# Mixture-of-experts layer: expert outputs scattered by row to a table by choice and token, and one shared chunk moved ahead of the experts

## The chip, the core and the metric

The kernel runs on one core of one Trainium2 chip. The metric is the device time of one execution in microseconds, median of several. TensorE (PE) does the matmuls, VectorE (DVE), ScalarE (ACT) and GpSimd (POOL) the work beside them; SyncE (SP) issues the plain DMAs, POOL the indirect ones.

## What is computed

The reference has two layers on 8 batches of 256 tokens of width 256: cross attention over 77 context rows and a gated feed-forward part in each. The first layer's feed-forward part has a fixed expert per block of tokens. The second layer's is a mixture of experts, and only that is touched in its data flow:

```python
logits = h @ Wr
top_vals, top_idx = jax.lax.top_k(logits, TOP_K)
gates = jax.nn.softmax(top_vals, axis=-1)
...
pos = jnp.sum(jnp.cumsum(onehot, axis=0) * onehot, axis=-1) - 1
keep = pos < CAPACITY
...
xe = jnp.zeros((E_ROUTED, CAPACITY, D), h.dtype).at[idx, pos_c].set(h[tok], mode='drop')
...
ye = jnp.einsum('ecf,efd->ecd', jax.nn.silu(a) * b, W2)
out_slots = ye[jnp.clip(idx, 0, E_ROUTED - 1), jnp.clip(pos_c, 0, CAPACITY - 1)]
out_slots = out_slots * (gat * keep.astype(gat.dtype))[:, None]
routed = jnp.zeros((Tn, D), h.dtype).at[tok].add(out_slots)
shared = jax.nn.silu(h @ W1s) * (h @ W3s) @ W2s
out = routed + SHARED_SCALE * shared
```

Each of 2048 tokens chooses two of seven experts with 732 slots each (F = 1024), and a shared expert takes all tokens. Everything is float32; a product is made of three float32r matmuls, from a high and a low part of each operand.

## The kernel before

The program is written by hand, engine by engine, with semaphores. Its parts in order are the first attention (to about 190 us), the first feed-forward layer (to 290), the second attention (to 485), and then the mixture.

Tokens lie in 16 tiles of 128 rows (T), two to a batch; the residual `xs` holds them all. The shared expert works on four chunks of 512 tokens: for each, eight hidden blocks f (gate and up matmuls on PE, SiLU on ACT, product and low part on DVE), then four "downs" j into two PSUM buffers `bank_p`, each added to the residual by DVE (`shared_add`, L1371). A routed expert works on its 732 slots in two halves of 366 (`expert` on each engine), with six downs of 122 rows, which DVE copies to `y_out` (L1411).

The order of the mixture before: chunk 0 is mixed into the end of the attention and the routing. DVE makes slot numbers (`routing_slots`, L1462). POOL then scatters the tokens' rows from `yh` to the table of slots `xe` in memory, 32 indirect DMAs of 128 rows (L1751). PE, ACT and DVE do chunk 1 meanwhile (`shared(1)`). SP waits for the whole scatter and loads expert 0's slots into `xe_in` (`load_slots`, L412); PE transposes them (`slots_t`, L723, transposes at L731). Then the seven experts run, the first and the last written out, the others in a loop. SP stores each expert's outputs to the table `ye` by slot (`store_outputs`, L416). After the last store POOL gathers, for each tile and each of the two choices, 128 rows by slot number (L1759), and PE does chunks 2 and 3 beside it. DVE adds the gathered rows with their weights (`add_routed`, L1531), one tile t at a time, between the hidden blocks and shared adds of these chunks; SP stores `xs` in five pieces.

In the first attention SP also clears `xe` from a zeroed `yh` (`zero_slots`, L297), one eighth per batch.

Of the kernel before, what the change touches and what calls it, by code (L numbers as in the profile page):

```python
# [25 lines left out]
P = 128  # L26
# [14 lines left out]
SLOTS = E1 * CAP  # L41
TT, TR = 6, CAP // 6
# [6 lines left out]
def flamingo_program(nc, x, ctx_t, attn_w, rows, cols, gates, router_w, w_first, w_second, xe, ye, v_d, out):  # L49
    with ExitStack() as scope:  # L50
# [14 lines left out]

        xs = sb("residual", [P, T, D])
# [6 lines left out]
        yh = sb("yh", [P, B, HALVES * D])  # L73
# [14 lines left out]
        base_e = sb("base_e", [P, E1])  # L88
        phase = place[0]
# [73 lines left out]
        slot_get = sb("slot_get", [P, 2 * T], I32)  # L163
# [3 lines left out]
        yh_rows = yh[:].rearrange("p b n -> p (b n)")  # L167
        xe_in = yh_rows[0:TR, 0:TT * D].rearrange("p (j n) -> p j n", j=TT)
        y_out = yh_rows[0:TR, TT * D:2 * TT * D].rearrange("p (j n) -> p j n", j=TT)
        assert max(end_late, end_ffn) <= nc.sbuf_usable_end, (end_late, end_ffn, nc.sbuf_usable_end)  # L170

        def yg(k, t):

            if k == 1:
                return yh_rows[:, t * D:(t + 1) * D]
            n = B * S // 2 // D
            half = (act_hi, act_lo)[t // (KT * n)]
            return half[:, t // n % KT, t % n * D:(t % n + 1) * D].bitcast(F32)
# [37 lines left out]
        ys_psum, ys_done = sem("ys_psum"), sem("ys_done")  # L216
        xe_load, xet_psum, xe_hi_done, xe_ready = sem("xe_load"), sem("xet_psum"), sem("xe_hi_done"), sem("xe_ready")
# [20 lines left out]
        EARLY = SHARED_CHUNKS // 2  # L238
# [4 lines left out]
        STREAM = E1 + 2  # L243

        assert SLOTS * D % (P * B) == 0 and SLOTS * D // P // B <= B * HALVES * D
# [26 lines left out]
        def _(sp):  # L272
# [86 lines left out]
            def place_outputs(e):  # L359
# [3 lines left out]
                for j in range(P // C0):  # L363
                    sp.dma_start(yh[i * C0:(i + 1) * C0, j::P // C0, part * D:(part + 1) * D],
                                 y0_rows[j * C0:(j + 1) * C0, e % 2, :, :]).then_inc(y0_moved, 16)
# [60 lines left out]
            sp.wait_ge(xet_psum, 4)  # L426
# [1404 lines left out]
```

## Time and profile before

| what | us |
|---|---|
| median of 3 runs | 1002.83 (1002.78 to 1004.04) |
| the profiled execution | 1006.52 |
| its span in the profile | 1004.8 |
| PE busy | 898.2 (89%) |
| DVE busy | 642.2 (64%) |
| ACT busy | 429.7 (43%) |
| POOL busy | 389.7 (39%) |

The span goes from the first to the last instruction recorded. Times in the trace count from its start. A busy PE does not mean a PE at its peak, and the mean over the span hides stages with different limits: PE shows 90% or more in the slices of the experts and 70 to 80% in many of the attention. In a timeline row the first number is the start, the second the time to the end of the last instruction of the row; brackets hold the engine's idle time just before and what ended it. Busy shares don't tell what a wait is worth; the chain of waits and the timelines do.

### The profile page before, as it was taken

How to read it: one execution, taken by the hardware profiler on the slowest of the kernel's cores; microseconds unless marked ns; L12 is line 12 of the kernel's file. 1: busy time of each engine (PE TensorE's matmuls, PEld its weight loads, DVE VectorE, ACT ScalarE, POOL GpSimd, SP SyncE). 2: the span in 40 equal slices, each digit the busy share in tenths (PEclk: the TensorE clock that was granted, in tenths of full speed). 3: DMA queues.
4: the chain of work that ended last, by engine and by line, in shares of the span. 5: the costliest groups of instructions: out<-in, count | busy, mean ns of one | idle time of the engine just before them, and what ended most of it. 6: DMA issues, size and time to landing. Idle time of an engine off the chain costs nothing.

```text
span 1004.8 us, 17237 instructions
## 1 busy us (share of the span) xinstructions
PE 898.2 (89%) x5464; PEld 801.1 (80%) x5464; DVE 642.2 (64%) x1268; ACT 429.7 (43%) x936; POOL 389.7 (39%) x383
## 2 busy tenths in 40 slices
PE   5898887899977888888899199999999999999997
PEld 3666666799965666667688199999999999999887
DVE  3899997455458999995855055555555555554555
ACT  2444554477654443445223053535353535343411
POOL 4666775477747766664567000000000000000173
PEclk9899999899989999999999599999999999999999
DMA  5421113267540000002111241313232313131143
GB/s 194 132 71 37 37 63 96 65 208 215 173 136 11 12 10 16 10 8 65 63 64 66 74 120 64 125 62 120 65 118 66 118 66 118 41 114 43 46 121 116
DMA packets 77104, 84.16 MB, mean 84 GB/s; under 512 B 34350, under 2 KB 49906, under 8 KB 76932
## 3 DMA queue, kind: packets, MB, share of 16 engines
q1 hardware_dynamic: 73988, 76.14, 24.4%
q0 software_dynamic: 3072, 7.46, 2.4%
q8 instruction: 24, 0.39, 0.2%
q14 instruction: 20, 0.16, 0.1%
HBM read 64.57 MB, written 18.10 MB: 82 GB/s over the span
## 4 chain that ended last, share of the span: by engine, by line
PE 53%; DVE 24%; issue 8%; POOL 7%; DMA 5%; ACT 2%; DVEq 1%; POOLq 0%; SPq 0%; ACTq 0%
PE score L250 9%; PE score L249 9%; PE score L251 9%; DVE total L1161 6%; PE bank_p L249 5%; PE bank_p L251 5%; PE bank_p L250 5%; DVE xn L1116 5%; DVE mx L1152 4%; POOL slots_in L1751 3%; DMA yh<-slots_in 2%; PE bank L516 2%; DVE prob L1156 2%; DVE stats L1091 2%; DMA slots_out<-yh 2%
## 5 line engine op out<-in xcount | busy, mean ns | idle before, releaser
L961 ACT ACTIVATE silu<-score 128x366 f32<-128x366 f32 (+1 forms) x144 | 72.6, 504 | 281.3 <-PE score L251 281.2
L1759 POOL DMA_INDIRECT act_hi<-slots_out,slot_get x8 | 8.1, 1007 | 397.9 <-DMA slots_out<-yh 395.8
L1292 DVE TENSOR_TENSOR prod<-silu,score 128x366 f32<-128x366 f32 (+1 forms) x144 | 81.9, 569 | 108.6 <-ACT silu L961 108.5
L250 PE MATMUL score<-xe_lo,w_hi 128*128 128x366 f32 x448 | 148.7, 332 | 0.0
L249 PE MATMUL score<-xe_hi,w_hi 128*128 128x366 f32 x448 | 148.6, 332 | 0.0
L251 PE MATMUL score<-xe_hi,w_lo 128*128 128x366 f32 x448 | 147.3, 329 | 0.0
L249 PE MATMUL bank_p<-w_hi,hid_hi 128*122 128x256 f32 (+1 forms) x464 | 131.8, 284 | 2.6 <-DVE residual L1374 1.3
L250 PE MATMUL bank_p<-w_lo,hid_hi 128*122 128x256 f32 (+1 forms) x464 | 130.3, 281 | 0.0
L251 PE MATMUL bank_p<-w_hi,hid_lo 128*122 128x256 f32 (+1 forms) x464 | 130.0, 280 | 0.0
L1610 POOL TENSOR_TENSOR prob<-prob,recip 128x616 f32<-128x616 f32 x64 | 96.6, 1512 | 65.5 <-DVE recip L1163 65.4
L841 ACT ACTIVATE prob<-prob 128x616 f32<-128x616 f32 x64 | 45.9, 717 | 120.6 <-DVE prob L1156 120.5
L1620 POOL TENSOR_TENSOR w_lo<-raw,w_hi 128x512 fp32r<-128x512 f32 x62 | 81.9, 1352 | 25.8 <-ACT w_hi L802 23.4
L249 PE MATMUL score<-act_hi,w_hi 128*128 128x512 f32 (+2 forms) x256 | 88.0, 344 | 3.2 <-DVE prod L1292 3.2
L249 PEld LDWEIGHTS bank_p<-w_hi,hid_hi 128*122 128x122 f32 (+1 forms) x464 | 85.5, 184 | 4.0 <-DVE residual L1374 1.5
L497 PE MATMUL score<-kb,q_t 128*128 (+2 forms) x256 | 84.7, 457 | 3.1 <-ACT q_t L835 2.7
L251 PE MATMUL score<-act_hi,w_lo 128*128 128x512 f32 (+2 forms) x256 | 87.0, 340 | 0.0
L250 PE MATMUL score<-act_lo,w_hi 128*128 128x512 f32 (+2 forms) x256 | 86.7, 339 | 0.0
L251 PEld LDWEIGHTS bank_p<-w_hi,hid_lo 128*122 128x122 f32 (+1 forms) x464 | 85.8, 185 | 0.0
L250 PEld LDWEIGHTS bank_p<-w_lo,hid_hi 128*122 128x122 f32 (+1 forms) x464 | 85.7, 185 | 0.1
L249 PEld LDWEIGHTS score<-xe_hi,w_hi 128*128 128x128 f32 x448 | 84.8, 189 | 0.0
L250 PEld LDWEIGHTS score<-xe_lo,w_hi 128*128 128x128 f32 x448 | 84.7, 189 | 0.0
L251 PEld LDWEIGHTS score<-xe_hi,w_lo 128*128 128x128 f32 x448 | 84.5, 189 | 0.0
(170 smaller groups left out, 2039.1 us busy)
## 6 DMA issues: line engine op xcount, KB each, us to landing
raw<-w_second_d SPq DMA_DIRECT2D x108, 256.0 KB, 5.7
raw<-w_first_d SPq DMA_DIRECT2D x72, 256.0 KB, 3.4
slots_in<-yh SPq DMA_DIRECT2D x8, 640.5 KB, 3.1
yh<-slots_in SPq DMA_DIRECT2D x7, 732.0 KB
slots_out<-yh SPq DMA_DIRECT2D x7, 732.0 KB
v_blk<-values SPq DMA_DIRECT2D x256, 5.0 KB, 1.9
wa<-attn_w_d SPq DMA_DIRECT2D x8, 256.0 KB, 3.9
residual<-x_d SPq DMA_DIRECT2D x1, 1792.0 KB, 9.0
```

The lines of the kernel that those rows point to most:

```text
L249: nc.tensor.matmul(o, a_hi, b_hi, start=start, stop=False)
L250: nc.tensor.matmul(o, a_hi, b_lo, start=False, stop=False)
L251: return nc.tensor.matmul(o, a_lo, b_hi, start=False, stop=stop)
L497: last = nc.tensor.matmul(score[u % 2][:, c:c + w], q_t[:, dt, qt * P:(qt + 1) * P], kb[:, b % 2, dt, c:c + w], start=True, stop=True)
L841: nc.scalar.activation(pv, pv, ACT.Exp).then_inc(exp_done, 1)
L961: nc.scalar.activation(silu[0:rows_n, buf, 0:width], src, ACT.Silu).then_inc(silu_done, 1)
L1116: last = nc.vector.tensor_scalar(dst[:, h, :], src(h), m[:, h, 0:1], r[:, h:h + 1], ALU.subtract, ALU.mult)
L1152: nc.vector.tensor_reduce(mx[:, u], of_heads(score[u % 2]), AX_X, ALU.max).then_inc(max_done, 1)
L1161: nc.vector.tensor_reduce(total[:, u], of_heads(prob[u]), AX_X, ALU.add).then_inc(sum_done, 1)
L1292: nc.vector.tensor_tensor(prod[0:rows_n, buf, 0:width], silu[0:rows_n, buf, 0:width], up, ALU.mult).then_inc(gu_free, 1)
L1610: nc.gpsimd.tensor_tensor(by_row(prob[u]), by_row(prob[u]), recip[:, u].unsqueeze(1).to_broadcast([P, KV, HT]), ALU.mult).then_inc(norm_do ...
L1620: return nc.gpsimd.tensor_tensor(w_lo[:, at, :], raw[:, slot_f, :], w_hi[:, at, :].bitcast(F32), ALU.subtract)
```

## The change

1. A row of `yh` gets a 257th element: the token's number in a table of 2 x 2048 rows by choice and token, less 8192 (the "home"). It is written by POOL after the zeroing, and again for the second choice between the two halves of the scatter. The table of slots gets rows of 257 elements (`slot_rows`) and 6144 rows, cleared as before; the table of outputs is cleared too.
2. When an expert's slots are loaded, DVE turns the 257th elements into row numbers (`slots_home`); an empty slot gets 8192, which is out of bounds and skipped.
3. POOL scatters each expert's six blocks of output rows to the table by choice and token as soon as they are copied: 42 indirect DMAs. SP's stores and the 32 gathers go; SP loads the finished table with eight plain DMAs of 128 x 4 x 256 elements.
4. Chunk 2 joins chunk 1 ahead of the experts, in one loop on PE; only chunk 3 is left behind them. DVE adds tiles 0 to 3 within blocks 4 to 7 of chunk 3, and tiles 4 to 12 ahead of its first shared add.
5. On PE all seven experts run in one loop; so the last one also loads, transposes and splits an eighth, empty expert's slots.

The core of the diff:

```diff
+ROW = D + 1
+XE_ROWS = 6144
+NOWHERE = 8192
...
+        xe = nc.dram_tensor("slot_rows", [XE_ROWS, ROW], F32, kind="Internal").ap()
...
-        yh = sb("yh", [P, B, HALVES * D])
+        yh = sb("yh", [P, T, ROW])
...
-        xe_in = yh_rows[0:TR, 0:TT * D].rearrange("p (j n) -> p j n", j=TT)
-        y_out = yh_rows[0:TR, TT * D:2 * TT * D].rearrange("p (j n) -> p j n", j=TT)
+        yh_rows = yh[:].rearrange("p t n -> p (t n)")
+        xe_in = yh_rows[0:TR, 0:TT * ROW].rearrange("p (j n) -> p j n", j=TT)
+        y_out = yh_rows[:, TT * ROW:TT * (ROW + D)].rearrange("p (j n) -> p j n", j=TT)
...
+        def yg4(k, q):
+
+            if k == 1:
+                return yh_rows[:, 4 * q * D:4 * (q + 1) * D].rearrange("p (t d) -> p t d", d=D)
+            return (act_hi, act_lo)[q // KT][:, q % KT, 0:4 * D].bitcast(F32).rearrange("p (t d) -> p t d", d=D)
...
-        EARLY = SHARED_CHUNKS // 2
+        EARLY = SHARED_CHUNKS - 1
...
-            zero_w = SLOTS * D // P // B
+            zero_w = XE_ROWS * ROW // P // B
+            zero_ye_at = ye[0:2 * T * P, :].rearrange("s d -> (s d)").rearrange("(p n) -> p n", p=P)
+            zero_ye_w = 2 * T * D // B
 
             def zero_slots(b):
                 sp.dma_start(zero_at[:, bass.ds(b * zero_w, zero_w)], yh_rows[:, 0:zero_w]).then_inc(zero_out, 16)
+                sp.dma_start(zero_ye_at[:, bass.ds(b * zero_ye_w, zero_ye_w)], yh_rows[:, 0:zero_ye_w]).then_inc(zero_out, 16)
...
-            def store_outputs(e):
-                sp.wait_ge(yr_copied, TT * e + TT)
-                rows_e = ye[bass.ds(e * CAP, CAP), :] if not isinstance(e, int) else ye[e * CAP:(e + 1) * CAP, :]
-                sp.dma_start(rows_e.rearrange("(j p) d -> p j d", p=TR), y_out).then_inc(y_stored, 16)
...
+            sp.wait_ge(home_ready, 1)
             load_slots(1)
...
+                    sp.wait_ge(home_ready, e + 2)
                     load_slots(e + 2)
-                store_outputs(e)
-
-            with sp.Fori(0, E1 - 2) as e:
+
+            with sp.Fori(0, E1 - 1) as e:
                 expert_loads(e, True)
-            expert_loads(E1 - 2, False)
             expert_loads(E1 - 1, False)
+
+            sp.wait_ge(xet_psum, 4 * (E1 + 1))
+            sp.wait_ge(home_ready, E1 + 1)
+            sp.wait_ge(y_stored, 16 * TT * E1)
+            ye_rows = ye[0:2 * T * P, :].rearrange("(k t p) d -> p k t d", k=2, p=P)
+            for q in range(4):
+                for k in range(2):
+                    sp.dma_start(yg4(k, q), ye_rows[:, k, 4 * q:4 * q + 4, :]).then_inc(gathered[q], 16)
...
-            shared(1)
+            with pe.Fori(1, EARLY) as c:
+                shared(c)
 
             slots_t(0, 0)
             slots_t(0, 1)
             pe.wait_ge(ys_done, 4 * EARLY)
-            expert(0, False)
-            with pe.Fori(1, E1 - 1) as e:
-                expert(e, False)
-            expert(E1 - 1, True)
+            with pe.Fori(0, E1) as e:
+                expert(e)
 
             shared_weights(STREAM - 1)
-            shared(2)
-            shared(3)
+            shared(EARLY)
...
+            def slots_home(e):
+
+                dve.wait_ge(xe_load, 16 * (e + 1))
+                one = home_of[0:TR, bass.ds(e, 1), :].rearrange("p a j -> p (a j)")
+                nc.vector.tensor_scalar(one, xe_in[:, :, D], float(NOWHERE), None, ALU.add).then_inc(home_ready, 1)
...
+                slots_home(e + 1)
                 for j in range(TT):
                     dve.wait_ge(yr_psum, TT * e + j + 1)
                     if j == 0 and not (isinstance(e, int) and e == 0):
-                        dve.wait_ge(y_stored, 16 * e)
-                    nc.vector.tensor_copy(y_out[:, j, :], bank_p[j % 2][0:TR, 0:D]).then_inc(yr_copied, 1)
+                        dve.wait_ge(y_stored, 16 * TT * e)
+                    nc.vector.tensor_copy(y_out[0:TR, j, :], bank_p[j % 2][0:TR, 0:D]).then_inc(yr_copied, 1)
...
+            slots_home(0)
+            expert(0)
+            with dve.Fori(1, E1) as e:
+                expert(e)
...
-            shared_add(EARLY, 0)
-            dve.wait_ge(ys_done, 4)
-            for j in range(1, 4):
-                shared_add(EARLY, j)
-                if j == 1:
-                    dve.wait_ge(gathered[0], 16 * 8)
-                for t in ((0,), (1,), (2, 3))[j - 1]:
+                if f >= 4:
+                    t = f - 4
+                    if t == 0:
+                        dve.wait_ge(gathered[0], 16 * 2)
                     add_routed(t)
-            dve.wait_ge(ys_done, 4 * (EARLY + 1))
-
-            for f in range(FT):
-                shared_hidden(EARLY + 1, f)
-                t = 4 + f
-                if t < 10:
-                    if t % 4 == 0:
-                        dve.wait_ge(gathered[t // 4], 16 * 8)
-                    add_routed(t)
-
-            for j, tiles in enumerate(((10, 11, 12), (13,), (14,), (15,))):
+
+            for j, tiles in enumerate((tuple(range(4, 13)), (13,), (14,), (15,))):
                 for t in tiles:
                     if t % 4 == 0:
-                        dve.wait_ge(gathered[t // 4], 16 * 8)
+                        dve.wait_ge(gathered[t // 4], 16 * 2)
                     add_routed(t)
                 dve.wait_ge(final, 13 + j)
-                shared_add(EARLY + 1, j)
+                shared_add(EARLY, j)
...
+            nc.gpsimd.iota(home[:], [[T * P, 2], [P, T]], base=-NOWHERE, channel_multiplier=1).then_inc(home_kept, 1)
+            nc.gpsimd.iota(home_of[:], [[0, E1 + 1], [0, TT]], base=NOWHERE, channel_multiplier=0).then_inc(home_kept, 1)
             pool.wait_ge(masked, 4)
             attention(0)
+            pool.wait_ge(zero_out, 16 * 2 * B)
+            pool.wait_ge(home_kept, 2)
+            nc.gpsimd.tensor_copy(yh[:, :, D], home[:, 0, :]).then_inc(home_next, 1)
...
+            pool.wait_ge(home_next, 1)
             for k in range(2 * T):
                 t = k % T
+                if k == T:
+                    pool.wait_ge(scattered, 16 * T)
+                    nc.gpsimd.tensor_copy(yh[:, :, D], home[:, 1, :]).then_inc(home_next, 1)
+                    pool.wait_ge(home_next, 2)
                 nc.gpsimd.indirect_dma_start(
                     out=xe, out_offset=bass.IndirectOffsetOnAxis(ap=slot_put[:, k:k + 1], axis=0),
-                    in_=yh[:, t // HALVES, t % HALVES * D:(t % HALVES + 1) * D], in_offset=None,
+                    in_=yh[:, t, :], in_offset=None,
                     bounds_check=SLOTS - 1, oob_is_err=False).then_inc(scattered, 16)
-            pool.wait_ge(slots_ready, 1)
-            pool.wait_ge(y_stored, 16 * E1)
-            for t in range(T):
-                for k in range(2):
+
+            for e in range(E1):
+                pool.wait_ge(home_ready, e + 1)
+                for j in range(TT):
+                    pool.wait_ge(yr_copied, YR_FREE + TT * e + j + 1)
                     nc.gpsimd.indirect_dma_start(
-                        out=yg(k, t), out_offset=None, in_=ye,
-                        in_offset=bass.IndirectOffsetOnAxis(ap=slot_get[:, k * T + t:k * T + t + 1], axis=0),
-                        bounds_check=SLOTS - 1, oob_is_err=False).then_inc(gathered[t // 4], 16)
+                        out=ye, out_offset=bass.IndirectOffsetOnAxis(ap=home_of[:, e, j:j + 1], axis=0),
+                        in_=y_out[:, j, :], in_offset=None,
+                        bounds_check=2 * T * P - 1, oob_is_err=False).then_inc(y_stored, 16)
```

How this moves the instructions:

On POOL, from the last low parts of shared chunk 0 on, the program stood so before (`slots_in` is the table of slots in memory, `slots_out` the table of expert outputs, `yh` the SBUF tile that holds the tokens' rows and later the gathered rows):

```order
L1616 TENSOR_TENSOR act_lo<-stage,act_hi 128x2x256
L1702 TENSOR_TENSOR hid_lo<-prod,hid_hi 128x512 x5
L1751 DMA slots_in<-yh,slot_put 5124x256 x32
L1759 DMA act_hi<-slots_out,slot_get 128x256
L1759 DMA yh<-slots_out,slot_get 128x256
```

and now:

```order
L1619 TENSOR_TENSOR act_lo<-stage,act_hi 128x2x256
L1705 TENSOR_TENSOR hid_lo<-prod,hid_hi 128x512 x5
L1763 DMA slot_rows<-yh,slot_put 6144x257 x16
L1761 CAST yh<-home 128x16
L1763 DMA slot_rows<-yh,slot_put 6144x257 x16
L1772 DMA slots_out<-yh,home_of 5124x256 x42
L53 UNCONDITIONAL_BRANCH
```

The 32 gathers (the two rows of L1759 alternate 16 times) are gone; a cast of the home column stands between two halves of the scatter, and 42 scatters of expert outputs follow it directly.

On SP, at the end of the loop over experts, before:

```order
L438 REGISTER_ALU
L438 COMPARE_AND_BRANCH
L410 DMA raw<-w_second_d 128x512 x8
L402 DMA raw<-w_second_d 128x512 x4
L419 DMA slots_out<-yh 122x6x256
L410 DMA raw<-w_second_d 128x512 x8
L402 DMA raw<-w_second_d 128x512 x4
```

and now:

```order
L445 REGISTER_ALU
L445 COMPARE_AND_BRANCH
L421 DMA raw<-w_second_d 128x512 x8
L413 DMA raw<-w_second_d 128x512 x4
L455 DMA act_hi<-slots_out 128x4x256
L455 DMA yh<-slots_out 128x4x256
```

Both stores of outputs after the loop are gone, and the loads of the table `slots_out` (the last two rows, four times in all) stand behind the last weights.

## Rows read from the trace of the kernel before

**Rows 1.** The page: the profiled execution.

```profile
span 1004.8 us, 17237 instructions
```

**Rows 2.** The chain of waits around the slots (start, us, engine, line).

```profile
552.19 2.25 DMA slots_in<-yh,slot_put
554.45 19.59 DMA yh<-slots_in
```

**Rows 3.** PE's timeline: the first slots' transposes (start, us; idle before, releaser).

```profile
574.08 1.48 PE L731 MATMUL bank<-ident,yh 122*128 122x122 f32 x6 [22.14 <-DMA yh<-slots_in]
```

**Rows 4.** POOL's timeline: first and last of 32 scatters.

```profile
510.82 1.23 POOL L1751 DMA_INDIRECT slots_in<-yh,slot_put  x1 [1.97 <-DVE slot_put L1478]
...
552.19 0.97 POOL L1751 DMA_INDIRECT slots_in<-yh,slot_put  x1 [0.30 <-issue]
```

**Rows 5.** DVE's timeline: last adds of chunks 0 and 1, first product after.

```profile
518.08 0.48 DVE L1374 SCALAR_TENSOR_TENSOR residual<-bank_p,tanh_gate,residual 128x256 f32<-128x256 f32 x1 [2.35 <-PE bank_p L251]
...
551.98 0.48 DVE L1374 SCALAR_TENSOR_TENSOR residual<-bank_p,tanh_gate,residual 128x256 f32<-128x256 f32 x1 [2.35 <-PE bank_p L251]
...
581.00 0.54 DVE L1292 TENSOR_TENSOR prod<-silu,score 128x366 f32<-128x366 f32 x1 [2.28 <-ACT silu L961]
```

**Rows 6.** Windows: stretch and length, busy of each engine, PEclk, DMA share, GB/s.

```profile
556.00:564.00 8.00, 0.00 (x0) 0.00 (x0) 0.00 (x0) 0.00 (x0) 0.00 (x0) 0.50 0.13 46
487.20:490.20 3.00, 3.00 (x9) 2.32 (x8) 1.44 (x2) 0.47 (x1) 2.64 (x3) 0.50 0.83 253
581.00:930.00 349.00, 349.00 (x2407) 348.66 (x2406) 188.36 (x373) 149.88 (x331) 0.00 (x0) 1.00 0.28 89
953.00:960.00 7.00, 6.82 (x57) 6.52 (x56) 2.84 (x5) 1.01 (x2) 5.48 (x6) 1.00 0.33 97
968.00:972.00 4.00, 4.00 (x20) 3.27 (x18) 0.53 (x2) 1.12 (x2) 3.08 (x4) 1.00 0.65 205
```

**Rows 7.** SP's queue: stores of the last three experts' outputs.

```profile
831.38 0.28 SPq L419 DMA_DIRECT2D slots_out<-yh  x1
...
881.69 0.28 SPq L419 DMA_DIRECT2D slots_out<-yh  x1
...
930.93 0.28 SPq L419 DMA_DIRECT2D slots_out<-yh  x1
```

**Rows 8.** DVE's timeline from the last expert copy to the end.

```profile
930.48 0.42 DVE L1411 COPY yh<-bank_p 122x256 f32<-122x256 f32 x1 [2.42 <-PE bank_p L251]
...
944.72 0.69 DVE L1292 TENSOR_TENSOR prod<-silu,score 128x512 f32<-128x512 f32 x1 [0.83 <-ACT silu L961]
...
953.49 1.49 DVE L1300 TENSOR_TENSOR hid_lo<-prod,hid_hi 128x512 fp32r<-128x512 f32 x2
...
958.61 0.48 DVE L1374 SCALAR_TENSOR_TENSOR residual<-bank_p,tanh_gate,residual 128x256 f32<-128x256 f32 x1 [2.43 <-PE bank_p L251]
...
991.18 0.48 DVE L1535 SCALAR_TENSOR_TENSOR residual<-act_lo,weight,residual 128x256 f32<-128x256 f32 x1
...
992.10 0.48 DVE L1535 SCALAR_TENSOR_TENSOR residual<-act_lo,weight,residual 128x256 f32<-128x256 f32 x1
...
1002.12 0.48 DVE L1374 SCALAR_TENSOR_TENSOR residual<-bank_p,tanh_gate,residual 128x256 f32<-128x256 f32 x1 [1.44 <-PE bank_p L251]
```

**Rows 9.** PE's timeline: the transposes after the last attention step.

```profile
485.74 0.63 PE L460 MATMUL bank<-ident,xn 128*128 128x128 f32 x4 [3.50 <-DVE xn L1142]
```

**Rows 10.** DMA issues: count, KB each, median us to landing.

```profile
slots_in<-yh SPq DMA_DIRECT2D x8, 640.5 KB, 3.1
...
wa<-attn_w_d SPq DMA_DIRECT2D x8, 256.0 KB, 3.9
```

**Rows 11.** SP's queue in the first attention: a batch's values.

```profile
95.19 13.18 SPq L287 DMA_DIRECT2D v_blk<-values  x16
```

**Rows 12.** PE's timeline: where such values are read next.

```profile
112.44 1.91 PE L516 MATMUL bank<-prob_t,v_blk 128*128 128x256 f32 x8
```

**Rows 13.** POOL's timeline near the start.

```profile
12.19 1.27 POOL L1589 TENSOR_TENSOR residual<-residual,row 128x512 f32<-128x512 f32 x1 [4.86 <-DVE row L1247]
```

More of the change, by code:

```diff
@@ L88, in flamingo_program @@
         base_e = sb("base_e", [P, E1])
+        home = sb("home", [P, 2, T], I32)
+        home_of = sb("home_of", [P, E1 + 1, TT], I32)
         phase = place[0]
@@ L698, in shared_gate_up @@
                 pe.wait_ge(gu_free, n + 2)
-                gate_up(n, f, PIECE, *([a[:, kt, c * PIECE:(c + 1) * PIECE] for kt in range(KT)] for a in (act_hi, act_lo)))
+                gate_up(n, f, PIECE, *([a[:, kt, bass.ds(c * PIECE, PIECE)] for kt in range(KT)] for a in (act_hi, act_lo)))
             def shared_down(c, j):
-                if c == EARLY and j == 0:
-                    pe.wait_ge(yr_copied, TT * E1)
-                if 4 * c + j >= 2:
+                if isinstance(c, int) and c == EARLY and j == 0:
+                    pe.wait_ge(yr_copied, YR_FREE + TT * E1)
+                if not isinstance(c, int) or 4 * c + j >= 2:
                     pe.wait_ge(ys_done, 4 * c + j - 1)
@@ L733, in slots_t, with expert @@
                     last.then_inc(xet_psum, 1)
-            def expert(e, last_one):
+            def expert(e):
                 for hf in range(2):
@@ L752, in expert @@
                     pe.wait_ge(hid_ready, hid_count(GU_ROUTED + 2 * FT * e + FT * (j // 3) + FT - 1))
[L753 to L754 removed]
+                    pe.wait_ge(yr_copied, TT * e + j - 1 + YR_FREE)
                     down(bank_p[j % 2][0:TR, 0:D], j * TR, TR).then_inc(yr_psum, 1)
@@ L1071, in _ @@
             nc.scalar.activation(e_dif[:], e_dif[:], ACT.Exp).then_inc(e_done, 1)
-            shared(1)
+            for c in range(1, EARLY):
+                shared(c)
             slots_hi(0, 0)
             slots_hi(0, 1)
-            with act.Fori(0, E1 - 1) as e:
-                expert(e, False)
-            expert(E1 - 1, True)
-            shared(2)
-            shared(3)
+            with act.Fori(0, E1) as e:
+                expert(e)
+            shared(EARLY)
         @block.vector
@@ L1400, in expert @@
                             routed_low(e, hf if f > 0 else 0, g)
-                        if hf == 1 and f == FT // 2 and not last_one:
+                        if hf == 1 and f == FT // 2:
                             slots_lo(e + 1, 0)
@@ L1521, in _ @@
                 shared_add(0, j)
-            shared(1)
+            for c in range(1, EARLY):
+                shared(c)
             slots_lo(0, 0)
             slots_lo(0, 1)
-            expert(0, False)
-            with dve.Fori(1, E1 - 1) as e:
-                expert(e, False)
-            expert(E1 - 1, True)
+            slots_home(0)
+            expert(0)
+            with dve.Fori(1, E1) as e:
+                expert(e)
             def add_routed(t):
```

62 lines of the change are left out of this document (26 added, 36 removed).

## Prediction

> **What bounds the kernel now.** I read the chain of waits first. In it the last of 32 scatters lands 2.25 us after its issue at 552.19, and the load of the first expert's slots takes from 554.45 to 574.08 (19.59 us) [rows 1, 2]. In PE's timeline the reader should see the price of that: the transposes at 574.08 come after 22.14 us of idle PE [rows 3]. POOL's timeline gives the cause: 32 indirect DMAs issued from 510.82 to 552.19, one every 1.3 us, against a single shared chunk to cover them [rows 4]. That chunk goes from the last add of chunk 0 at 518.08 to its own last add at 551.98, thus 33.90 us [rows 5]. The windows show why the slot load is slow: while it runs alone, the DMA share is 0.13, two of 16 engines, at 46 GB/s. They also show PE busy for 349.00 of 349.00 us from 581 to 930 [rows 6], so within the experts nothing can be gained by other waits. After the last copy at 930.48 the program needs 74.3 us more to the end of its span, with two chunks of 34 us as the body [rows 1, 8]; the 32 gathers run beside them. So PE's order bounds the kernel, and the only large hole in its second half is the 22 us in front of the experts.
>
> **The change, part by part.** Times are in the profiled execution: span 1004.8 us, 1006.52 us in all, 3.7 above the median of 1002.83.
>
> *Chunk 2 ahead of the experts.* PE leaves chunk 2 at 551.98 + 33.90 = 585.9, where it began the transposes at 574.08: **+11.8**. This holds if the slots are there. The scatter keeps its start and pitch; its new pause after 16 issues (landing 2.3, a small copy, less the pitch) costs about 2 us, so the last one is issued at 554.3 and lands at 556.6. With 19.6 us for the load the slots are in at 576.2, 9.7 us early. Loop registers I cost at nothing: PE ran its loop over experts without a gap [rows 6].
>
> *The cold clock goes.* PE's granted clock is 0.50 in the hole, its 1.2 GHz level [rows 6]. From the first transpose at 574.08 to the first product at 581.00 are 6.92 us [rows 3, 5]. Bounds on the gain are 0 and 3.5 (all of it at twice the speed); part of it is the chain over ACT and DVE, so I take half: **-1.8**.
>
> *Experts.* The loop now contains the last one too, which loads, transposes and splits the slots of an eighth, empty expert. The stores of experts 4, 5 and 6 were issued at 831.38, 881.69 and 930.93, so a loop expert takes 50.3 us and the last 49.2 [rows 7]: **+1.1**. The new DVE instruction (122 x 6) stands where DVE waits 2.4 us for each down; a copy of 122 x 256 took 0.42 [rows 8], so between 0 and 0.4 each, hidden, 0 taken. The 42 scatters replace seven stores. At a pitch of 1.3 us six take 8 us of a 50 us expert, on a POOL that was idle there, and DVE's wait for them comes one expert later: cost 0, save in the tail. If that cover were gone, every expert would be longer.
>
> Sum so far: the last copy starts at 930.48 + 11.8 - 1.8 + 1.1 = 941.6. Call this L.
>
> *The tail.* One chunk is left. In the old tail its f = 4 product came 14.2 us after the last copy, the last low parts ended at 24.5 (953.49 + 1.49), and the second down was added at 28.1 [rows 8]. Now DVE does tiles 0 to 3 inside f = 4 to 7, in waits of 0.8 us or more; a tile (two adds) takes 0.92 [rows 8]. Tile 3 ends at L + 25.4, then nine tiles stand ahead of the first shared add: 8.3 us, L + 33.7, and that add ends at L + 34.2. PE's third down waits for it, because there are two psum buffers, so PE idles from L + 28.1, six microseconds. After 3.50 us of idle PE [rows 9] its granted clock was 0.50 two microseconds later [rows 6], so the third down takes 5.1 in place of 2.8 (bounds 2.8 and 5.7), the fourth 2.8: L + 42.1. The last add and its 0.1 of delay make 42.7, and from the end of the last add (1002.12 + 0.48) to the end of the span took 2.2 [rows 1, 8]: L + 44.9, against 74.3 before: **-29.4**.
>
> *What covers the loads of the table.* The last scatter lands near L + 2.8 (0.4 for the copy, 0.1, 2.3 [rows 2, 8]). Then SP issues eight loads of 512 KB, 4.2 MB. Bounds: with nothing overlapped, 16 pieces of 256 KB at the 3.9 us that attention weights with 1 KB runs took, 62 us [rows 10]; overlapped, 4.2 MB at the 205 GB/s of the gathers and an output store together, 20.5 us and 2.5 of latency [rows 6]. I take the second, since eight DMAs stand behind each other in the queue without a wait. The first 1 MB is in at L + 10.4 and DVE wants it at L + 16; all is in at L + 26 and tile 12 wants it at L + 32.8. Hidden, with 7 us to spare.
>
> *Zeroing and home columns.* There are eight more DMAs of 512 KB, and the old eight grow from 640.5 to 771 KB [rows 10]. They delay what is queued behind them, the values of the next batch, by 0.5 us of issue and 3 us of transfer. SP issued such values from 95.19 for 13.18 us, so the first half was there by 104; PE read it at 112.44 [rows 11, 12]: cover of some 8 us. The two index fills on POOL at the start stand ahead of 4.86 us in which POOL waits for DVE [rows 13]; bounds 0 and that wait, hidden either way.
>
> Sum: 11.8 - 1.8 + 1.1 - 29.4 = **-18.3 us**, span 986.5; against the median 1002.83 the run should take **984.5 us**. The forecast's own range, from the clock bounds (-2.3 and +0.6 in the tail, +-1.8 in front): 981.5 to 987.
>
> **Rivals.**
>
> *The slots come later than chunk 2 ends.* For it: rows of 1028 bytes now, and a load on two engines. It decides once the load takes over 29.3 us (585.9 - 556.6), half as long again as 19.6. At twice, 39.2, PE idles 9.9 us and starts cold, +1.8: -6.6, 996.2 us. Against it: bytes per row hardly grow. The Trainium skill (DMA: Bandwidth & Descriptors, How a descriptor splits into AXI transactions) says that a descriptor which doesn't start on 256 bytes fetches from the boundary below; by it such a row costs at most 40 beats where an aligned one of 1024 costs 32, an estimate of 24.5 us for the load, and the stall stays away. No run here shows such rows yet.
>
> *The table's loads are late.* For it: while POOL's issue paced them, gathers of 1 KB rows reached only 97 GB/s [rows 6]. Below some 150 GB/s tile 12 waits. At 100 GB/s all is in at L + 47, and the end follows 12.3 us later (a tile, an add, a cold down, a warm one, the output): L + 59, -4 us, 999 us.
>
> *Slower: the loads of the table run on few engines.* The mechanism is the slot load's. At its 46 GB/s [rows 6] 4.2 MB take 91 us: all in at L + 94, end at L + 106, +43 us, 1046. It decides below 92 GB/s, where the loads end 46 us after their issue. Against it: 128 partitions, not 122, as for the weights with 1 KB runs, 256 KB of which landed in 3.9 us [rows 10], 67 GB/s with the latency in it. The same page of the Trainium skill (Why a DMA increments its semaphore by 16 and not by 1) says that a DMA issued by SP uses the largest count up to 16 that divides the outer sizes of both sides, which is 2 for 122 and 16 for 128; by that rule this rival falls, and the share of 0.13 for 122 agrees.
>
> *The hole does not close although the chunk is moved.* If scatter or slot load wait for something in chunk 2, the tail gives back only what the chunk costs in front: within 0.2%. Nothing in the order of the queues speaks for it: the scatter waits for the slot numbers only, and SP's first slot load stands ahead of the pieces that wait for chunk 2.
>
> **How the numbers follow.** A measurement here can tell about 0.2%, 2 us, from no change. The forecast has 72 in 100, late slots 10, late table loads 9, few engines 4, no change 2; 3 are for a tail shorter than forecast (PE not cold and DVE quicker), 978 to 981. Faster are the forecast, both cases of lateness and the short tail: 0.94. Same 0.02, slower 0.04. The likeliest time is 984.5. From 981 to 997 lie the forecast, late slots up to twice the load, and the milder half of the late table loads: 86 in 100, the narrowest range that leaves out no more than 2 in 10 with the bounds of the slot load in it.
>
> **What would show it.** Right: no PE gap of microseconds ahead of the first transposes, the slots landed before 586, a granted clock of 1.00 there; loop experts of 50.3 us each; the last scatter landing some 3 us behind the last copy; no DVE wait for the table's loads; a PE gap of some 6 us before the third down, and a half-rate clock after it. Wrong: PE waiting at the transposes for the slot rows; DVE waiting at tiles 0, 4, 8 or 12 for the table; experts longer than 51 us, which would mean that the scatters hold up DVE; a longer first attention stage, from the zeroing.

## The result and the profile after

The changed kernel takes 986.99 us (median of 8 runs, 984.15 to 990.21) against 1003.44 us for the kernel before on the same chip (8 runs, 1002.09 to 1007.93). The ratio is 0.9831, 95% interval 0.9807 to 0.9855: faster, by 15 to 19 us. The forecast was 984.5 us, 0.9817 of its own median, inside that interval. The profiled execution took 987.6 us, with a span of 985.9 against 1004.8 before [rows 1].

The span falls into stretches that can be compared from trace to trace, each from one profiled execution:

| stretch, us | before | forecast | after |
|---|---|---|---|
| start to first scatter | 510.8 | 510.8 | 505.95 |
| first scatter to first transposes of slots | 63.3 | 75.1 | 74.7 |
| first transposes to last expert copy | 356.4 | 355.7 | 359.7 |
| last expert copy to the end | 74.3 | 44.9 | 45.5 |

From the first scatter on the change saves 493.98 - 479.95 = 14.0 us, where 18.3 were forecast. What is off is the third stretch, by 4.0 us. The 4.9 us in the first stretch are taken up at the end.

First the hole. PE's timeline of the changed kernel, around the first slots' transposes, at a late stall in the first expert, and in the tail (start, us; idle before, releaser):

```profile
580.64 0.79 PE L745 MATMUL bank<-ident,yh 122*128 122x122 f32 x6
582.35 0.89 PE L745 MATMUL bank<-ident,yh 122*128 122x122 f32 x6 [0.92 <-DVE xe_lo L1397]
...
608.08 0.50 PE L257 MATMUL score<-xe_hi,w_hi 128*128 128x366 f32 x1 [2.49 <-DVE prod L1299]
...
974.64 0.58 PE L257 MATMUL bank_p<-w_hi,hid_hi 128*128 128x256 f32 x1 [6.24 <-DVE residual L1381]
```

The transposes follow chunk 2 without the 22.14 us of [rows 3], and six of them take 0.79 us where they took 1.48. The third line is a wait that the prediction did not have, the fourth one that it had. SP's queue and the timelines of VectorE and ScalarE show the cause of the third (SP: start, time to the end of the row's last issue):

```profile
551.84 0.26 SPq L425 DMA_DIRECT2D yh<-slot_rows  x1
554.93 10.79 SPq L413 DMA_DIRECT2D raw<-w_second_d  x4
584.53 0.26 SPq L425 DMA_DIRECT2D yh<-slot_rows  x1
589.90 11.70 SPq L421 DMA_DIRECT2D raw<-w_second_d  x8
```

```profile
584.30 0.16 DVE L1404 TENSOR_SCALAR home_of<-yh 122x6 int32<-122x6 f32 x1
...
606.46 0.63 ACT L812 ACTIVATE w_hi<-raw 128x512 fp32r<-128x512 f32 x1 [3.96 <-DMA raw<-w_second_d]
```

The second load of slots is issued at 584.53, behind VectorE's new instruction on the home column at 584.30, and the eight raw pieces behind it need SP until 601.6. The instructions on the raw tile say how: of the eight issues one took 7.1 us, the others 0.33, and the slowest landing took 16.5 us:

```profile
L421 SPq DMA_DIRECT2D raw<-w_second_d x8: 332/333/7117, 589.9 to 601.3; - x8
...
DMA to landing us min/median/max: 2.5/9.8/16.5
```

The windows of the changed kernel (columns as in [rows 6]) tell the rest:

```profile
588.00:590.00 2.00, 2.00 (x14) 2.00 (x13) 1.59 (x3) 1.46 (x5) 0.00 (x0) 1.00 0.14 47
600.00:602.00 2.00, 2.00 (x14) 2.00 (x13) 0.98 (x2) 0.87 (x4) 0.00 (x0) 1.00 1.07 283
605.60:608.00 2.40, 0.00 (x0) 0.00 (x0) 0.52 (x2) 1.54 (x4) 0.00 (x0) 1.00 0.19 73
608.00:611.00 3.00, 2.92 (x10) 2.92 (x11) 2.57 (x6) 1.65 (x4) 0.00 (x0) 0.55 0.33 105
626.00:930.00 304.00, 304.00 (x2106) 303.66 (x2105) 164.26 (x331) 130.03 (x288) 35.86 (x37) 1.00 0.27 87
949.00:952.00 3.00, 3.00 (x15) 2.47 (x14) 1.95 (x4) 1.92 (x5) 0.00 (x0) 1.00 1.10 349
955.00:958.00 3.00, 3.00 (x15) 2.49 (x14) 2.96 (x7) 1.26 (x3) 0.00 (x0) 1.00 0.80 254
958.00:961.00 3.00, 3.00 (x15) 2.49 (x14) 2.45 (x6) 1.12 (x2) 0.00 (x0) 1.00 0.00 0
975.00:978.00 3.00, 3.00 (x15) 3.00 (x15) 1.84 (x4) 0.00 (x0) 0.00 (x0) 0.50 0.09 36
```

While the load of slots runs alone, the DMA share is 0.14 at 47 GB/s; only then come the pieces, at 283 GB/s. PE runs dry after 605.6, and the stretch behind has a granted clock of 0.55, near the lower level of 1.2 GHz. From 626 to 930 PE is busy without a gap again, with POOL's scatters beside it (37 of the 42 start in this window). The loads of the table run at up to 349 GB/s and are all in before 958, 17 us after the last copy at 940.38. VectorE's timeline from that copy to the last add:

```profile
940.38 0.43 DVE L1425 COPY yh<-bank_p 122x256 f32<-122x256 f32 x1 [2.41 <-PE bank_p L259]
...
965.73 0.48 DVE L1550 SCALAR_TENSOR_TENSOR residual<-act_hi,weight,residual 128x256 f32<-128x256 f32 x1
...
974.10 0.48 DVE L1381 SCALAR_TENSOR_TENSOR residual<-bank_p,tanh_gate,residual 128x256 f32<-128x256 f32 x1
...
980.24 0.48 DVE L1381 SCALAR_TENSOR_TENSOR residual<-bank_p,tanh_gate,residual 128x256 f32<-128x256 f32 x1 [3.30 <-PE bank_p L259]
...
983.23 0.48 DVE L1381 SCALAR_TENSOR_TENSOR residual<-bank_p,tanh_gate,residual 128x256 f32<-128x256 f32 x1 [1.59 <-PE bank_p L259]
```

Nine tiles stand from 965.73 to 974.06, none of them behind a wait for a load; the first shared add follows at 974.10, the third down comes 0.5 us behind it at the lower clock, and its add at 980.24.

### The profile page after: what moved, and what is told of

Same layout as the page of the kernel before. It is cut to its first block, busy times and chain, and to the rows that moved or that the text cites. A ratio compares the mean times of both kernels' runs of the same rounds, so it can differ in the third digit from the quotient of the medians.

```text
span 985.9 us, 17543 instructions
## 1 busy us (share of the span) xinstructions
PE 895.9 (91%) x5476; PEld 801.6 (81%) x5476; DVE 643.2 (65%) x1279; ACT 430.2 (44%) x940; POOL 396.9 (40%) x397
## 4 chain that ended last, share of the span: by engine, by line
PE 61%; DVE 26%; issue 6%; ACT 2%; DMA 2%; POOL 2%; DVEq 1%; SPq 0%; POOLq 0%; ACTq 0%
PE score L257 11%; PE score L258 11%; PE score L259 11%; PE bank_p L257 6%; PE bank_p L258 6%; PE bank_p L259 6%; DVE total L1168 6%; DVE xn L1123 5%; DVE mx L1159 4%; DVE prob L1163 2%; DVE stats L1098 2%; DMA raw<-w_second_d 2%; PE bank L530 1%; PE score L485 1%; PE score L511 1%
## 5 line engine op out<-in xcount | busy, mean ns | idle before, releaser
L1772 POOL DMA_INDIRECT slots_out<-yh,home_of x42 | 40.8, 972 | 351.2 <-DVE yh L1425 349.1
L257 PE MATMUL score<-act_hi,w_hi 128*128 (+2 forms) x256 | 88.4, 345 | 1.3 <-DVE prod L1299 1.3
L258 PE MATMUL score<-act_lo,w_hi 128*128 (+2 forms) x256 | 87.0, 340 | 0.0
L259 PE MATMUL score<-act_hi,w_lo 128*128 (+2 forms) x256 | 87.0, 340 | 0.0
L522 PE MATMUL bank_p<-ident,prob 128*128 128x128 f32 x320 | 48.4, 283 | 41.2 <-ACT prob_t L858 20.9
```

The lines of the kernel that those rows point to most:

```text
L257: nc.tensor.matmul(o, a_hi, b_hi, start=start, stop=False)
L258: nc.tensor.matmul(o, a_hi, b_lo, start=False, stop=False)
L259: return nc.tensor.matmul(o, a_lo, b_hi, start=False, stop=stop)
L522: last = nc.tensor.transpose(bank_p[grp][:, i * P:(i + 1) * P], prob[u][:, j * P:(j + 1) * P], ident[:])
```

## The experiments

My theory: the change pays through two moves that need each other, chunk 2 over the hole and the table in place of the gathers; what the forecast missed is the load on two engines ahead of the first expert. The rivals: one part alone is the gain; or the miss has another cause (the new wait for the home column, the pieces themselves). The last three columns are the stretches of the table above, from the first scatter on. Each ratio is taken against the kernel before on the same chip, whose median was 1003.44 to 1005.70 us; so the ratios can be compared between rows, the medians only to some 2 us.

| kernel | median, us | ratio to before (95%) | scatter to transposes | to last copy | to the end |
|---|---|---|---|---|---|
| changed | 986.99 | 0.9831 (0.9807 to 0.9855) | 74.7 | 359.7 | 45.5 |
| e1_adds_first | 981.22 | 0.9752 (0.9719 to 0.9786) | 74.7 | 359.8 | 40.2 |
| e2_load_16_rings | 986.19 | 0.9792 (0.9756 to 0.9828) | 74.7 | 355.4 | 45.4 |
| e3_home_early | 984.63 | 0.9797 (0.9761 to 0.9833) | 74.7 | 357.4 | 45.1 |
| e4_chunk_only | 1016.03 | 1.0108 (1.0082 to 1.0133) | 74.7 | 356.1 | 76.7 |
| e5_table_only | 1005.78 | 1.0001 (0.9983 to 1.0019) | 66.6 | 358.8 | 70.3 |
| e6_table_122 | 1044.52 | one run | 74.7 | 359.1 | 101.7 |
| e7_before_16_rings | 990.18 | 0.9855 (0.9828 to 0.9881) | 49.4 | 356.5 | 74.8 |
| e8_both | 978.62 | 0.9747 (0.9719 to 0.9775) | 74.7 | 355.4 | 40.2 |
| e9_chunk_adds_first | 1008.75 | 1.0038 (1.0022 to 1.0053) | 74.7 | 356.0 | 69.2 |
| e10_before_all_16 | 984.62 | 0.9805 (0.9780 to 0.9830) | 49.5 | 356.4 | 70.2 |

### e1_adds_first: the wait ahead of the third down

```diff
-for j, tiles in enumerate((tuple(range(4, 13)), (13,), (14,), (15,))):
+for j, tiles in enumerate(((4, 5, 6), (7, 8, 9), (10, 11, 12), (13, 14, 15))):
+    shared_add(EARLY, j)
     for t in tiles:
...
+        if t >= T - 4:
+            dve.wait_ge(ys_done, t + 1)
         add_routed(t)
-    dve.wait_ge(final, 13 + j)
-    shared_add(EARLY, j)
```

SP's last two stores wait for `final` in place of `ys_done`.

> The changed kernel, but in the tail each shared add stands ahead of three of the routed tiles 4 to 15 instead of behind nine of them; tiles 12 to 15 follow their own shared add. Theory: the 6.24 us of idle PE ahead of the third down, and the half clock after it, come from the nine tiles that stand ahead of the first shared add. Then the idle time is under 0.5 us, the four downs follow each other every 2.8 us at a granted clock of 1.00, and VectorE becomes the bound: from the first add at L + 25.3 (L is the start of the last copy) twelve tiles of 0.92 us and four adds of 0.5 us end at L + 38.4, and the span ends at L + 41, where it ended at L + 45.5: 4.5 us less, a median of some 982.5 us. Rival: the loads of the table had little to spare, and tiles 8 and 12 wait for them instead: VectorE shows a wait of over 1 us for a load in front of tile 8 or 12, and the gain is under 2 us.

Measured: 40.2 us from the last copy (942.28) to the end, 5.3 less than in the changed kernel. VectorE's timeline shows the adds 3.14 us apart, without a wait of its own, the first as soon as tile 3 is done:

```profile
967.62 0.48 DVE L1381 SCALAR_TENSOR_TENSOR residual<-bank_p,tanh_gate,residual 128x256 f32<-128x256 f32 x1
...
977.05 0.48 DVE L1381 SCALAR_TENSOR_TENSOR residual<-bank_p,tanh_gate,residual 128x256 f32<-128x256 f32 x1
```

And its window shows the clock at its upper level, with PE idle for 0.01 us of six:

```profile
970.00:976.00 6.00, 5.99 (x51) 5.78 (x49) 5.79 (x14) 0.00 (x0) 0.00 (x0) 1.00 0.22 87
```

So the order of the tail alone cost 5.3 us, and VectorE, not a load, is the next bound: the rival falls.

### e2_load_16_rings: the load on two engines

```diff
-sp.dma_start(xe_in, rows_e.rearrange("(j p) d -> p j d", p=TR)).then_inc(xe_load, 16)
+src = rows_e.rearrange("(j p) d -> p j d", p=TR)
+sp.dma_start(xe_in[0:112], src[0:112]).then_inc(xe_load, 16)
+sp.dma_start(xe_in[112:TR], src[112:TR]).then_inc(xe_load, 16)
```

Waits on `xe_load` count 32 per expert.

> The changed kernel, but every load of slots (122 partitions) is issued as two, of 112 and of 10 partitions. Theory: the load of the second expert's slots, at 47 GB/s and a DMA share of 0.14, holds up SP for 7.1 us in the issue of the raw pieces behind it; so ScalarE waits 3.96 us for a raw piece in the first expert, PE idles 2.49 us and runs 3.7 us at a clock of 0.58. With the load spread, its DMA share is over 0.5 and it takes less than 8 us, SP issues the eight pieces without being held up by microseconds, and neither wait is there: from the first transposes to the last copy 355.7 us, 4 less than the 359.7 of the changed kernel, a median of some 983 us. The Trainium skill (DMA: Bandwidth & Descriptors, Why a DMA increments its semaphore by 16 and not by 1) gives 16 engines for 112 partitions and 10 for 10. Rival A: the eight raw pieces themselves (2 MB in 8 us at 283 GB/s) come too late: ScalarE still waits 2 us or more. Rival B: the share stays at 0.14: engines are not chosen by the count of partitions, and nothing changes.

Measured: 355.4 us from the first transposes to the last copy, 4.3 less than in the changed kernel and 0.3 from the forecast's 355.7. The windows show the second load over within some 4 us of its issue at 587.37, at a share up to 1.08, where it took over ten at 0.14:

```profile
589.00:590.00 1.00, 1.00 (x8) 1.00 (x7) 0.50 (x1) 0.45 (x1) 0.00 (x0) 1.00 0.87 279
590.00:591.00 1.00, 1.00 (x8) 1.00 (x7) 0.02 (x1) 0.53 (x2) 0.00 (x0) 1.00 1.08 343
591.00:592.00 1.00, 1.00 (x8) 1.00 (x7) 1.00 (x3) 0.86 (x2) 0.00 (x0) 1.00 0.23 60
592.00:593.00 1.00, 1.00 (x8) 1.00 (x7) 0.65 (x2) 0.60 (x2) 0.00 (x0) 1.00 0.00 0
```

The raw tile shows that SP is not held up any more, and that the slowest piece lands in 5.1 us in place of 16.5:

```profile
L421 SPq DMA_DIRECT2D raw<-w_second_d x8: 332/332/362, 592.7 to 601.0; - x8
...
DMA to landing us min/median/max: 2.5/3.0/5.1
```

ScalarE's wait for a raw piece and PE's gap are gone; both rivals fall. The median does not show the gain: it is 986.19 where 983 was expected, runs of one kernel differ by some 6 us, and the intervals of the ratios overlap (0.9756 to 0.9828 here, 0.9807 to 0.9855 for the changed kernel). What shows it is the stretch in the trace.

### e3_home_early: the new wait of SP

```diff
+slots_home(0)
 slots_lo(0, 0)
 slots_lo(0, 1)
-slots_home(0)
```

> The changed kernel, but the instruction that reads the first expert's home column (122 x 6) stands ahead of the low parts of its slots on VectorE instead of behind them. Theory: SP's wait for it delays the second load of slots from the end of the transposes, 583.2, to 584.53; 1.3 us of the 3.96 that ScalarE waits for a raw piece are due to this. Then the load is issued within 0.3 us of the last transposes, ScalarE waits some 2.7 us and PE idles some 1.2 us: 1 to 2 us less in all, a median of some 985.5 us. Rival: the stall comes from the longer rows and the length of the load alone: ScalarE's wait stays within 0.5 us of 3.96 and the time stays within 1 us of 987.

Measured: the load was issued at 583.00, 2.6 us behind the start of the transposes (3.9 in the changed kernel), and the stretch fell by 2.3 us, where 1 to 2 were expected. The waits fell by less than expected: ScalarE waited 3.17 us (2.7 expected), and PE idled 1.71 (1.2 expected). The rival falls, though by little for the wait, which is 0.79 us shorter:

```profile
605.41 0.63 ACT L812 ACTIVATE w_hi<-raw 128x512 fp32r<-128x512 f32 x1 [3.17 <-DMA raw<-w_second_d]
```

With e9_chunk_adds_first this splits the wait of 3.96 us. Before, it was 1.15, with a first expert that began on a cold PE; in e9_chunk_adds_first, with chunk 2 ahead but the old rows and no home column, 2.5; in e3_home_early, with the new rows and the load issued as soon behind the transposes (2.6 us), 3.17; with the wait for the home column 3.96. The 0.7 us between e9_chunk_adds_first and e3_home_early go with the rest of the change; that the longer rows are their cause is not shown. SP's longest issue goes the same way: 5.09, 5.96, 6.06 and 7.12 us.

### e4_chunk_only and e9_chunk_adds_first: the chunk without the table

The kernel before with `EARLY = SHARED_CHUNKS - 1`, one chunk in the tail:

```diff
-shared(1)
-slots_t(0, 0)
+shared(1)
+shared(2)
+slots_t(0, 0)
...
-shared(2)
-shared(3)
+shared(EARLY)
```

(so on PE, ScalarE and VectorE). e4_chunk_only has the changed kernel's order of tiles in the tail, e9_chunk_adds_first all four shared adds first and then sixteen tiles.

> The kernel before with one part of the change alone: chunk 2 ahead of the experts, and in the tail the order of the changed kernel (nine tiles ahead of the first shared add). Stores of expert outputs by slot and 32 gathers stay as they were. Theory: the two parts only pay together. From the first scatter to the first transposes 74 us (63.3 before), the experts as before, 355 to 357 us; in the tail the last store by slot holds the gathers up by 18 us (930.93 to 948.96 before), 32 gathers at 1.3 us take 42 us more, and with one chunk in place of two nothing hides them: last gather issued at L + 60, in at L + 63, end of the span at L + 67 where it was L + 74. Sum against the kernel before: 11.4 - 0.5 - 7 = +4 us, a median of some 1007 us, slower. Rival: the gain is that of the closed hole, and the gathers run beside the one chunk well enough: the tail ends by L + 50 and the time is under 992 us.

Measured: slower, by 11.5 us (1016.03 against 1004.57) where 4 were expected. The hole is closed as well as by the whole change (74.7 us), so chunk 2 costs 11.4 us in front; but the tail, with one chunk less, gives nothing back: 76.7 us against 74.3. My expectation left out that tiles in VectorE's queue hold up the chunk's own work: the wait of 14.95 us for the first gathers stands inside the last chunk, and the last one ahead of the first shared add:

```profile
973.86 0.48 DVE L1538 SCALAR_TENSOR_TENSOR residual<-act_hi,weight,residual 128x256 f32<-128x256 f32 x1 [14.95 <-DMA yh<-slots_out,slot_get]
...
1006.63 0.48 DVE L1538 SCALAR_TENSOR_TENSOR residual<-act_lo,weight,residual 128x256 f32<-128x256 f32 x1 [7.06 <-DMA yh<-slots_out,slot_get]
```

> Chunk 2 ahead of the experts alone, as in the run of that name, but with all sixteen routed tiles behind the four shared adds in the tail, so that no wait for a gather stands ahead of work of the last chunk. In that run VectorE waited 14.95 us for the first gathers inside the chunk, and PE idled 13.7 and 21.4 us for it; the tail took 76.7 us. Theory: that excess is the tile order's, and the gathers alone set the end: last gather issued at L + 60.6, 3 us to its landing, the last tile and the output 3.3 us: tail 67 us, sum 11.4 - 0.3 - 7.3 = +4 us against the kernel before, a median of 1006 to 1010 us. Rival: the gathers themselves come later than that (they queue behind the output stores), and the tail stays over 73 us, 1014 us or more.

Measured: 1008.75 us and a tail of 69.2 (67 expected), still slower than before by 0.2 to 0.5%. Its first gather is issued 18.9 us behind the last copy, its last at 997.55, 60.0 us behind it: with one chunk left, store and gathers set the end. The rival falls.

### e5_table_only: the table without the chunk

The changed kernel with `EARLY = SHARED_CHUNKS // 2`, `shared(EARLY + 1)` behind the experts, and the old order of the tail:

```diff
-with pe.Fori(1, EARLY) as c:
-    shared(c)
+shared(1)
...
 shared(EARLY)
+shared(EARLY + 1)
```

> The changed kernel with chunk 2 put back behind the experts, the tail in the order of the kernel before, and all else of the change kept: rows scattered to the table, no gathers, eight loads of the table. Theory: the two parts only pay together. The hole ahead of the first transposes is back, some 24 us of idle PE (22.1 before and 2 for the pause in the scatter), the experts take about 1 us more for the load and the transposes of an empty eighth; in the tail two chunks of 34 us bind PE and hide the loads, so the end is at L + 70 to L + 72, where it was L + 74. Sum 2 + 1 - 3 = 0: a median of 1001 to 1005 us, no change that can be measured. Rival: leaving the gathers out is a gain of its own in the tail (VectorE waited 9.6 us for them before): the tail ends by L + 66 and the time is under 997 us.

Measured: ratio 1.0001. The hole is back, and with the pause in the scatter 3.4 us longer:

```profile
575.78 1.48 PE L745 MATMUL bank<-ident,yh 122*128 122x122 f32 x6 [25.48 <-DMA yh<-slot_rows]
```

The experts cost 2.4 us more, the tail gives 4.1 back: it takes 70.3 us, and not the rival's 66. So neither part alone makes the kernel faster, and both together take 15 to 19 us off.

### e6_table_122: the price of the slower rival

```diff
-sp.dma_start(yg4(k, q), ye_rows[:, k, 4 * q:4 * q + 4, :]).then_inc(gathered[q], 16)
+sp.dma_start(yg4(k, q)[0:122], ye_rows[0:122, k, 4 * q:4 * q + 4, :]).then_inc(gathered[q], 16)
+sp.dma_start(yg4(k, q)[122:P], ye_rows[122:P, k, 4 * q:4 * q + 4, :]).then_inc(gathered[q], 16)
```

> The changed kernel, but each of the eight loads of the table is issued as two, of 122 and of 6 partitions. This prices the slower rival of the prediction, loads of the table on few engines. Theory: as with the slots, 122 partitions run on two engines at some 47 GB/s: 4.0 MB take 85 us, VectorE waits for tiles 0, 4, 8 and 12, the last tiles come at about L + 90, the end at L + 104, some 58 us later than in the changed kernel: 1045 us. Rival: the engines are not chosen by the count of partitions: the time stays within 5 us of 987.

Measured: 1044.52 us. A window in the middle of the loads shows an idle chip behind two engines:

```profile
995.00:1005.00 10.00, 0.00 (x0) 0.00 (x0) 0.00 (x0) 0.00 (x0) 0.00 (x0) 0.50 0.14 49
```

VectorE waits at tiles 0, 4, 8 and 12, for 10.3 to 17.3 us each. The same bytes, cut at 122 partitions, thus cost 56 us more in the tail (101.7 against 45.5).

### e7_before_16_rings and e10_before_all_16: the old kernel with loads spread

e7_before_16_rings has the edit of e2_load_16_rings in the kernel before; e10_before_all_16 has the same for the stores too.

```diff
-sp.dma_start(rows_e.rearrange("(j p) d -> p j d", p=TR), y_out).then_inc(y_stored, 16)
+dst = rows_e.rearrange("(j p) d -> p j d", p=TR)
+sp.dma_start(dst[0:112], y_out[0:112]).then_inc(y_stored, 16)
+sp.dma_start(dst[112:TR], y_out[112:TR]).then_inc(y_stored, 16)
```

> The kernel before with one edit: each load of slots (122 partitions) is issued as two, of 112 and of 10 partitions, as in the run with the changed kernel, where the DMA share went from 0.14 to 0.67 and the load was over in 4 us. Theory: of the 22.1 us hole 15 us are the load on two engines, and 7 are the scatter's end. Then PE idles some 7 us ahead of the first transposes, from the first scatter to the transposes 48 to 50 us where it took 63.3, the rest stays, tail included: 14 us less, a median of some 989 us, about the gain of the whole change. Rival: the load isn't the price of the hole, rather the latency of the scatters behind it: PE still idles over 15 us and the time is over 996 us.

Measured: 990.18 us; the gap ahead of the transposes is 8.26 us, so 13.9 of 22.14 were the load's width. The rival falls.

```profile
557.62 1.48 PE L733 MATMUL bank<-ident,yh 122*128 122x122 f32 x6 [8.26 <-DMA yh<-slots_in]
```

> The kernel before with both its loads and its stores of slots (122 partitions) issued as two, of 112 and 10 partitions; nothing else of the change. Theory: beside the 14 us that the loads give, the last store lands in some 5 us in place of 18, the gathers start 13 us earlier, VectorE's 10 us of waits for gathers go, and the two chunks bind PE: from the last copy to the end 69 to 71 us in place of 74.8: a median of some 985 us, as fast as the whole change. Rival: the tail is bound by the order of tiles and adds, not by the gathers: it stays within 1 us of 74.8, and the time at 990.

Measured: 984.62 us and a tail of 70.2. The first gather starts 5.9 us behind the last copy (912.40), where it took 18.5, and VectorE waits for none:

```profile
918.30 1.05 POOL L1763 DMA_INDIRECT act_hi<-slots_out,slot_get  x1 [369.47 <-DMA slots_out<-yh]
```

Two small edits to the old kernel give what the whole change gives (0.9805 against 0.9831, intervals overlap). With its own loads spread (e2_load_16_rings, 0.9792) the change is not clearly faster than that either.

### e8_both: the changed kernel with both repairs

The edits of e1_adds_first and e2_load_16_rings together.

> The changed kernel with the two edits that were tried apart: shared adds ahead of the routed tiles in the tail, and loads of slots as 112 and 10 partitions. Theory: they touch different stages, so their gains add up: from the first transposes to the last copy 355.4 us, from there to the end 40.2 us, where the changed kernel took 359.7 and 45.5: 9.6 us less than 987, a median of some 977.5 us. Rival: one of the gains is the other's cover (the loads of the table are later beside something, or DMA queues meet): less than 7 us, over 980 us.

Measured: 978.62 us, the fastest of all. The stretches are those of the two edits apart, 355.4 and 40.2, so the gains add up in the trace: 9.6 us less than the changed kernel. The medians differ by 8.4, and the rival falls. Only here does the interval of a kernel with the change lie wholly below that of e10_before_all_16: 0.9719 to 0.9775 against 0.9780 to 0.9830.

## Why the prediction held, and where it did not

**Chunk 2 ahead: held.** Forecast +11.8, measured +11.4 (74.7 against 63.3). The pause in the scatter cost 2.2 us, as forecast about 2, with a wait of 1.44 for the landing, a cast of 0.51 and the next issue 0.80 later. The slots were in ahead of time: the load issued at 551.84 and the four pieces behind it had all ended by 575, where the DMA share falls to nothing, and PE wanted the slots at 580.64. In e5_table_only, where PE did wait for them, the load took 19.8 us (555.98 to 575.78), as forecast 19.6. The rival of late slots did not come. The longer rows ran at 47 GB/s, the old ones at 46 [rows 6], so the prediction's estimate of 24.5 us for a load of such rows did not come.

**The cold clock and the experts: the step that failed.** Forecast -1.8 and +1.1, thus 355.7 us; measured 359.7. The clock's gain was there, 1.4 us of 1.8 (the first product came 5.48 us behind the first transposes, where it took 6.92), but an earlier PE arrives earlier at the raw pieces of the next weights, and these stand behind the second load of slots on SP. The sentence "PE ran its loop over experts without a gap" was read from a trace in which the first expert began cold and ScalarE's wait of 1.15 us was just hidden:

```profile
598.53 0.63 ACT L802 ACTIVATE w_hi<-raw 128x512 fp32r<-128x512 f32 x1 [1.15 <-DMA raw<-w_second_d]
```

The change added a wait for the home column in front of that load and somewhat longer rows; I had costed the DVE instruction of 0.16 us at nothing and had not asked who waits for it: SP, and behind SP eight loads. e2_load_16_rings gives the size, 4.3 us, and with the stall gone the forecast is met within 0.3. Of the 4.3, 2.3 go with the wait for the home column (e3_home_early); the rest goes with the earlier PE, and perhaps with the longer rows, which no run tried apart. In e9_chunk_adds_first, without either of these additions, PE still idled 0.99 us at this place.

**The tail: held, with two sizes off, of which one counts.** Forecast 44.9 us, measured 45.5. PE idled 6.24 us (forecast six), the third down took 5.6 us from 974.64 to its add (forecast 5.1), which is nearly all of the miss. The loads of the table came at up to 349 GB/s, not 205, and were in by some L + 17, not L + 26: the cover was some 15 us and not 7, so it made no difference here. e1_adds_first shows that the wait was the order's.

**The rivals.** Few engines was priced right: 1046 forecast, 1044.52 when brought about. What spoke against it is now shown from both sides, in e6_table_122 and e2_load_16_rings: 122 partitions run at a share of 0.14, 112 and 10 at up to 1.08. The Trainium skill (DMA: Bandwidth & Descriptors, Why a DMA increments its semaphore by 16 and not by 1) makes the number of engines the largest count up to 16 that divides the outer sizes; these shares agree. "The hole does not close" did not come: the 22.14 us are gone in every run with chunk 2 ahead. A chunk moved without gain does occur, but by the tail: e9_chunk_adds_first.

**Zeroing, home columns, scatters by row: held.** Loop experts take 50.3 us (scatters at 625.91 and 676.25), as forecast 50.3; nothing in the first attention is longer (the last sum of head weights there starts at 166.85, before at 167.41).

**The sum.** From the first scatter on, 14.0 us of 18.3. The medians differ by 16.5, so some 2.5 us lie ahead of the scatter, a stretch that the forecast put at nothing; the two traces differ there by 4.9. That the median came within 2.5 us of the forecast is thus luck in part. (The forecast's own range had a slip as well: by its bounds it begins at 980.4 us, not 981.5.) Of the 4.9 us, 1.6 lie in the last attention step, with the granted clock. The window of the kernel before in that step:

```profile
449.00:453.00 4.00, 4.00 (x15) 2.83 (x14) 3.48 (x5) 2.94 (x6) 1.48 (x1) 0.57 0.06 10
```

and the same work in the changed kernel, after the same instructions:

```profile
447.00:450.00 3.00, 3.00 (x17) 2.34 (x16) 2.93 (x5) 2.14 (x5) 1.49 (x1) 1.00 0.08 13
```

Among the profiled executions the first scatter starts at 506.51 to 511.98 in five kernels with the old front and at 503.77 to 509.14 in seven with the new one. The ranges overlap; whether some two microseconds of it belong to the change, and what made the rest of the 4.9, stays open.

## What to carry to other kernels

Before work is moved to cover a slow transfer, ask why the transfer is slow: the DMA share named two engines of 16, and a cut of 122 partitions into 112 and 10, in loads and stores, gave as much as the whole restructuring. Two moves may each be worth nothing alone and much together, when one removes the cover that the other needs: cost a change part by part against the tail that each part would leave. And where a wait goes away, look at what the engine meets next, one queue further: a load without a reader in a hurry becomes the bound when the reader comes sooner.

## What the runs showed that I had not expected

A load on two engines costs more than its own length: the issue of the next DMA on the same queue took 7.1 us where others took 0.33, and the raw pieces behind it took up to 16.5 us to land. With the load spread the issue took 0.36 us at most and the landing 5.1. Loads with 16 engines reached 349 GB/s from the table and 382 GB/s beside raw pieces (e7_before_16_rings):

```profile
554.00:555.00 1.00, 0.00 (x0) 0.00 (x0) 0.00 (x0) 0.00 (x0) 0.00 (x0) 0.50 1.09 382
```

The granted clock differs between executions of the same instructions: the last attention step took 12.1 us in five of twelve profiles, with four microseconds at 0.57 to 0.62 in it, near the 1.2 GHz level, and 10.6 us in the other seven, at 1.00. Old and new fronts are among both.
